# Weight loads of a two-direction Mamba and feed-forward kernel: cut into ten pieces and issued one large load at a time

## The chip, the cores and the metric
The kernel runs on the 8 cores of one Trainium2 chip. Each core takes 2 of the 16 sequences (256 tokens of 128 channels), with all the weights; the cores exchange nothing. The metric is the device time of the slowest core in microseconds.

## What is computed
Float32 throughout. `_mamba` runs forwards and, with other weights, backwards over each sequence; then a ternary feed-forward of hidden width 512.

```python
def _mamba(x, in_w, conv_w, conv_b, xproj_w, dt_w, dt_b, Alog, Dp, out_w):
    xz = x @ in_w.T
    xi, z = jnp.split(xz, 2, axis=-1)                    # 256 inner channels each
    u = silu(causal_conv4(xi) + conv_b)
    x_dbl = u @ xproj_w.T                                # dt (8), B (16), C (16)
    delta = jax.nn.softplus(dt @ dt_w.T + dt_b)
    dA = jnp.exp(delta * -jnp.exp(Alog)); dBu = delta * Bm * u
    h = dA * h + dBu                                     # scan over 256 tokens, 16 states
    y = sum_n(h * Cm) + u * Dp
    return y * jax.nn.silu(z) @ out_w.T

x = x + ln(affine_ln(concat(mamba_fw + x, flip(mamba_bw + xb)) @ proj_w.T + proj_b))   # x: ln(x)
h = jax.nn.silu(_tlin(x, w1_w, w1_s)) * _tlin(x, w2_w, w2_s)
h = gelu(_tlin(h, h1_w, h1_s)); h = gelu(_tlin(h, h2_w, h2_s))
x = x + ln(_tlin(h, w3_w, w3_s))
```

## The kernel before
**Engines and order.** Each engine has its program written out by hand as a list of steps in `ORDER` (line 68); `take` in each engine's block issues them in that order and waits on semaphores for what a step needs. `f0` and `f1` are the front parts (norm, projections, convolution, delta) of a core's two sequences, `b0`, `b1`, `b2` the back parts (output projection, norms, feed-forward): b0 the whole first sequence, b1 and b2 the halves of the second.

**The scan.** `TILES` (line 59) lists ten tiles (sequence, q, first token, tokens); q is 0, 1 for the forward direction and 2, 3 for the backward one, 128 channels each. Tiles 0 to 3 are the first sequence; 4 and 5 the first halves of the second sequence's forward channels, 6 and 7 its backward ones, 8 and 9 the second halves of the forward ones. A tile has four units of 32 channels times 4 groups of states on 128 partitions, 40 units in all. For unit u:
- ACT makes `decay{u}` (line 661), exp of delta times A, from delta_rep (the first four units from PSUM instead).
- PE makes `dbu{u}` (line 960), delta times B times u, as 64 small matmuls for a unit of 256 tokens; two PSUM buffers, so it waits for scan u-2.
- DVE runs `scan{u}` (line 895, or 888 for second halves).
- POOL multiplies by C (line 521, `prod`), for which it waits for c_rep at the first unit of a direction.
- PE sums over the states (`sums`, lines 973 and 979), DVE gates with silu(z) (`gate`, line 826).
Scan u of tile n waits until `sums` of tile n-2 is done. On PE, `f1:bt1` (line 1050, 64 matmuls) stands between dbu16 and dbu17.

**What SP moves.** All transfers are issued by SP, in order; its list is `ORDER["sp"]` (line 117), behind 14 loads of small weights.
- `c{s}{d}` stores the rows of C to device memory (line 393), `cl{s}{d}` loads them back, repeated on the partitions, as c_rep: four issues of 128 KB (line 400).
- `dstore{s}{g}` stores delta of a group of channels, four issues (line 409), after the `mark` step of DVE or POOL.
- `rep{n}` loads delta_rep for tile n, four issues of 128 KB (line 421). There are two buffers (NREP), so it waits until the decays of tile n-2 are done. ACT waits for all four at decay 4n. Tile 2 and 3 need dstore02, 4 and 5 (and 8 and 9) dstore10, 6 and 7 dstore12.
- `affine` loads three rows of 64 KB, `ffn_in` w1_t and w2_t (256 KB each), `ffn_h1` and `ffn_h2` h1_t and h2_t (1 MB each, 8 KB a partition), all on semaphore w_ffn. PE reads them from step b0:a2 on (line 1088), after dbu31.

Between these SP waits only for the data that a transfer needs, never for a load in front of it.

Of the kernel before, what the change touches and what calls it, by code (L numbers as in the profile page):

```python
# [24 lines left out]
NJ, DW = 4, 32  # L25
# [13 lines left out]
NREP = 2  # L39
# [10 lines left out]
def steps(text):  # L50
# [66 lines left out]
    "sp": steps("c00 ffn_h2 cl00 dstore01 rep1 dstore02 c01 rep2 cl01 affine ffn_in rep3 c10 dstore10 rep4 ffn_h1 c11 "  # L117
                 "rep5 cl10 dstore12 cl11 rep6 rep7 rep8 rep9 out0 out1 out2"),
}
PE_ORDER = ORDER["pe"]  # L120
WARM = 5
# [101 lines left out]
def build(nc, x, w, out):  # L223
# [8 lines left out]
    with ExitStack() as ctx:  # L232
# [153 lines left out]
        @block.sync  # L386
        def _(sp):
            def load(dst, src, s_):
                sp.dma_start(dst, src).then_inc(s_, 16)

            def c_store(s, d):
                done(sp, "act", f"f{s}:xd{d}")
                sp.dma_start(c_dram[s, d], XD[RANK + NS:RANK + 2 * NS, s, d, :]).then_inc(c_out[s][d], 16)

            def c_load(s, d):

                sp.wait_ge(c_out[s][d], 16)
                for j in range(NJ):
                    rows = c_dram[s, d].rearrange("(m j) l -> j m l", j=NJ)[j:j + 1]
                    sp.dma_start(CR[DW * j:DW * (j + 1), s, d, :, :],  # L400
                                 rows.to_broadcast([DW, NK, L])).then_inc(c_in[s][d], 16)

            def delta_store(s, g):

                group = [t for t in GROUPS[s] if t[0] == g][0]
                q = slice(g, group[-1] + 1)
                done(sp, "dve" if s == 0 and g < DT else "pool", f"f{s}:mark{g}")
                for r in range(NR):
                    sp.dma_start(delta_dram[s, q, :, r].rearrange("q p l -> p q l"),
                                 DEL[DW * r:DW * (r + 1), s, q, :]).then_inc(delta_out[s][g], 16)  # L410

            def rep_load(n):

                s, q, _, _ = TILES[n]
                group = [g for g in GROUPS[s] if q in g][0]
                sp.wait_ge(delta_out[s][group[0]], 16 * NR)
                if n >= NREP:

                    sp.wait_ge(dA_ready, (n - NREP + 1) * NR)
                for j in range(NJ):  # L420
                    sp.dma_start(REP[DW * j:DW * (j + 1), n % NREP, :, :],
                                 delta_dram[s, q]) \
                        .then_inc(rep_in[n % NREP], 16)

            load(XT[:, 0, :, :], x_seq[0], x_in[0])
            load(n_in[:, 0, :], w["in_t"][:, 0, 0:DI], w_in[0])
            load(tap_rows[:, :], w["taps"].rearrange("a d (k c) -> (a d k) c", k=TAPS), w_taps)
            load(cols[:, :], w["columns"], w_cols)
            sp.wait_ge(padded, 2)
            load(xpT[:, :, 0:RANK + 2 * NS], w["xproj_t"], w_front)  # L430
            load(dtT[0:RANK, :, :], w["dt_t"], w_front)
            load(AR[:, :, :], w["a_log"], w_alog)
            load(n_in[:, 1, :], w["in_t"][:, 1, 0:DI], w_in[1])
            load(XT[:, 1, :, :], x_seq[1], x_in[1])
            load(zT[:, :, :].rearrange("p (d t) c -> p d (t c)", d=2), w["in_t"][:, :, DI:2 * DI], w_z)
            load(n_out, w["out_w"], w_comb)
            load(PT, w["proj_t"], w_comb)
            load(w3row[:, :], w["w3_s"].to_broadcast([128, C]), w_w3)
            load(w3T[:, :, :], w["w3_t"], w_w3)
            def out_store(b):  # L440
                s, ts = BACKS[b]
                done(sp, "dve", f"b{b}:res_d")
                t = slice(ts[0], ts[-1] + 1)
                sp.dma_start(out_seq[s][:, t, :], X1[:, s, t, :]).then_inc(out_done, 16)

            def take(step):
                if step == "affine":
                    load(lnw[:, :], w["ln_w"].to_broadcast([128, C]), w_affine)
                    load(lnb[:, :], w["ln_b"].to_broadcast([128, C]), w_affine)
                    load(pb[:, :], w["proj_b"].to_broadcast([128, C]), w_affine)  # L450
                elif step == "ffn_in":
                    load(w1T[:, :], w["w1_t"], w_ffn)
                    load(w2T[:, :], w["w2_t"], w_ffn)
                elif step == "ffn_h1":
                    load(h1T[:, :, :], w["h1_t"], w_ffn)
                elif step == "ffn_h2":
                    load(h2T[:, :, :], w["h2_t"], w_ffn)
                elif step[:3] == "rep":
                    rep_load(int(step[3:]))
                elif step[:3] == "out":  # L460
                    out_store(int(step[3:]))
                else:
                    {"c": c_store, "cl": c_load, "dstore": delta_store}[step[:-2]](int(step[-2]), int(step[-1]))

            for step in ORDER["sp"]:
                take(step)
            sp.wait_ge(out_done, 16 * len(BACKS))
# [441 lines left out]
        def _(pe):  # L909
# [73 lines left out]
            def take(step):  # L983
# [101 lines left out]
                    pe.wait_ge(gated, (NQ, len(TILES) - 2, len(TILES))[s])  # L1085
                    i_ = combine(s, [1], False, True) if s == 2 else combine(s, range(NQ), True, True)
                elif kind in ("a", "b"):
                    pe.wait_ge(w_ffn, 64)
                    done(pe, "act", f"{st}:xT")
                    if s == 2:  # L1090

                        pe.wait_ge(scan_done, ALL_UNITS)
                        pe.wait_ge(gated, len(TILES))
                    i_ = mm(o, {"a": w1T, "b": w2T}[kind][:, 128 * n:128 * (n + 1)], X2T[:, BACKS[int(step[1])][0], columns(step)],  # L1094
                            start=True, stop=True)
                elif kind in ("h1_", "h2_"):
                    w_, src = {"h1_": (h1T, FA[BACKS[s][0]]), "h2_": (h2T, FG[BACKS[s][0]])}[kind]
                    made, of = {"h1_": ("dve", "mul"), "h2_": ("act", "gelu1_")}[kind]
                    done(pe, made, *(f"{st}:{of}{k}" for k in range(HT)))
                    for k in range(HT):  # L1100
                        i_ = mm(o, w_[:, k, 128 * n:128 * (n + 1)], src[:, k, columns(step)], start=(k == 0), stop=(k == HT - 1))  # L1101
                elif kind == "w3":
                    done(pe, "pool", "w3")
                    for k in range(HT):
                        done(pe, "act", f"{st}:gelu2_{k}")
                        for i, t in enumerate(BACKS[s][1]):
                            i_ = mm(o[:, C * i:C * (i + 1)], FA[BACKS[s][0]][:, k, 128 * t:128 * (t + 1)], w3T[:, k, :],  # L1107
                                    start=(k == 0 and i == 0), stop=(k == HT - 1 and i == len(BACKS[s][1]) - 1))
# [65 lines left out]
```

## Time and profile before

| | |
|---|---|
| median of 3 runs | 181.46 us (181.34 to 183.14) |
| the profiled execution | 182.04 us |
| its span, slowest core (5) | 180.3 us (cores 172.8 to 180.3) |
| PE busy | 147.0 us, 82% |
| DVE busy | 135.8 us, 75% |
| ACT busy | 127.4 us, 71% |
| POOL busy | 89.9 us, 50% |
| moved by DMA | 13.05 MB, 72 GB/s in the mean |

The span runs from the first to the last instruction of one core. Times in the rows below are us from that core's first instruction. Busy shares are averages over stages: to about 45 us the first sequence starts up, to about 145 us scans run, then PE does the feed-forward. "issue" names idle time for which the profile shows nothing that was waited for.

### The profile page before, as it was taken

The numbers are of one execution on the slowest core, as the hardware profiler recorded it, in microseconds if no ns is written. First come the engines' busy times: TensorE is split into PE (matmuls) and PEld (weight loads), VectorE is DVE, ScalarE is ACT, GpSimd is POOL, SyncE is SP. The second block draws the span as 40 slices with busy tenths as digits, with TensorE's granted clock in tenths as the row PEclk, the third lists the DMA queues.
The fourth block names the chain that finished last, engine by engine and source line by source line (L and its number), as shares of the span: only waits on it lengthen the run. The fifth ranks groups of instructions, "written<-read, shape, count | busy, mean of one in ns | idle before, by whom it ended". The sixth has DMA issues, their size and how long they took to land.

```text
span 180.3 us, 7871 instructions; the slowest of 8 cores (172.8 to 180.3 us)
## 1 busy us (share of the span) xinstructions
PE 147.0 (82%) x3404; PEld 116.5 (65%) x3404; DVE 135.8 (75%) x233; ACT 127.4 (71%) x297; POOL 89.9 (50%) x80
## 2 busy tenths in 40 slices
PE   7984499879950899765399796889999999999990
PEld 7863377646640776534348564646678789999990
DVE  2799989999993499995248999999989882602134
ACT  3337766999999378956407999989976578087560
POOL 6000206339599078895470779879926820210002
PEclk9999969999997599999759999999999999999999
DMA  3663911502445400289551333003000000000001
GB/s 70 122 176 105 214 42 35 119 5 62 140 114 173 96 7 4 58 208 293 127 148 45 93 105 109 20 4 120 4 2 4 4 0 0 4 0 2 4 0 58
DMA packets 9443, 13.05 MB, mean 72 GB/s; under 512 B 2288, under 2 KB 7480, under 8 KB 9152
## 3 DMA queue, kind: packets, MB, share of 16 engines
q1 hardware_dynamic: 9408, 12.55, 27.0%
q8 instruction: 27, 0.44, 1.0%
q14 instruction: 8, 0.07, 0.2%
HBM read 11.29 MB, written 1.25 MB: 70 GB/s over the span
## 4 chain that ended last, share of the span: by engine, by line
PE 40%; DVE 13%; issue 8%; ACT 3%; DVEq 0%; ACTq 0%
PE bank L1101 12%; DVE prod L895 8%; PE dbu L960 7%; PE y L979 5%; PE bank L1094 3%; PE dbu L1101 3%; ACT decays L661 3%; PE y L973 2%; PE bank L1060 2%; PE bank L1107 1%; DVE b_on_diagonals L807 1%; DVE normed L712 1%; PE y L1101 1%; PE bank L933 1%; PE dbu L1094 1%
## 5 line engine op out<-in xcount | busy, mean ns | idle before, releaser
L521 POOL TENSOR_TENSOR prod<-prod,c_rep 128x1024 f32<-128x1024 f32 (+1 forms) x38 | 74.6, 1980 | 19.9 <-DVE prod L895 18.6
L895 DVE TENSOR_TENSOR_SCAN prod<-decays,dbu 128x1024 f32<-128x1024 f32 (+1 forms) x32 | 63.3, 2006 | 12.0 <-PE dbu L960 9.8
L661 ACT ACTIVATE decays<-delta_rep,a_rep 128x256 f32<-128x256 f32 (+1 forms) x144 | 53.2, 449 | 5.9 <-DMA delta_rep<-delta_rows 3.6
L960 PE MATMUL dbu<-b_on_diagonals,du_t 64*32 64x128 f32 x2048 | 41.5, 291 | 11.0 <-issue 5.8
L960 PEld LDWEIGHTS dbu<-b_on_diagonals,du_t 64*32 64x32 f32 x2048 | 31.6, 112 | 20.5 <-issue 10.9
L476 POOL TENSOR_TENSOR rstd<-var_eps,minus_half 128x1 f32<-128x1 f32 (+1 forms) x9 | 5.2, 580 | 50.4 <-DVE var_eps L705 50.4
L548 ACT ACT_TABLE_LOAD x20 | 25.7, 1283 | 1.1 <-PEq L1163 0.7
L1101 PE MATMUL bank<-ffn_of_sequence,h_t 128*128 128x128 f32 (+1 forms) x128 | 22.5, 329 | 0.0
L1101 PEld LDWEIGHTS bank<-ffn_of_sequence,h_t 128*128 128x128 f32 x128 | 19.1, 191 | 2.2 <-issue 0.6
L979 PE MATMUL y<-prod,fold 128*32 128x256 f32 (+1 forms) x320 | 17.4, 359 | 2.5 <-issue 1.7
L979 PEld LDWEIGHTS y<-prod,fold 128*32 128x32 f32 x320 | 10.1, 117 | 8.5 <-issue 3.8
L625 ACT ACTIVATE du_t<-bank 128x512 f32<-128x512 f32 x8 | 4.7, 588 | 12.9 <-PE bank L1060 12.9
L888 DVE TENSOR_TENSOR_SCAN prod<-decays,state_between_stretches,dbu 128x128 f32<-128x128 f32 x32 | 12.5, 455 | 0.4 <-ACT decays L661 0.4
L794 DVE SCALAR_TENSOR_TENSOR u<-bank,tap_columns,u 128x255 f32<-128x255 f32 (+2 forms) x24 | 11.6, 482 | 0.9
L691 DVE BATCH_NORM_STATS2 stats<-bank 128x6 f32<-128x128 f32 x15 | 4.0, 290 | 9.4 <-PE bank L1107 8.1
L1060 PE MATMUL bank<-ident,du 128*32 128x128 f32 x256 | 9.0, 285 | 2.2 <-DVE du L773 2.0
L1060 PEld LDWEIGHTS bank<-ident,du 128*32 128x32 f32 x256 | 7.1, 115 | 4.4 <-DVE du L773 2.1
L807 DVE TENSOR_TENSOR b_on_diagonals<-two_small_idents,bank 128x2048 f32<-128x2048 f32 x4 | 9.1, 2268 | 0.0
L647 ACT ACTIVATE ffn_of_sequence<-bank,columns 128x256 f32<-128x256 f32 (+1 forms) x8 | 2.8, 419 | 8.3 <-PE bank L1101 8.3
L485 POOL TENSOR_TENSOR du<-delta,u 128x512 f32<-128x512 f32 x3 | 3.8, 1272 | 9.3 <-DVE delta L770 9.3
L1050 PE MATMUL bank<-xproj_t,u 128*32 128x8 f32 x256 | 3.2, 179 | 5.3 <-issue 4.5
L661 ACT ACTIVATE decays<-bank,a_rep 128x256 f32<-128x256 f32 x16 | 6.1, 489 | 2.0 <-PE bank L1040 2.0
(116 smaller groups left out, 207.4 us busy)
## 6 DMA issues: line engine op xcount, KB each, us to landing
delta_rep<-delta_rows SPq DMA_DIRECT2D x36, 128.0 KB, 3.0
h_t<-in_h_t_dram SPq DMA_DIRECT2D x2, 1024.0 KB, 8.4
c_rep<-c_rows SPq DMA_DIRECT2D x16, 128.0 KB, 5.2
w_t<-in_w_t_dram SPq DMA_DIRECT2D x3, 256.0 KB, 8.1
delta_rows<-delta SPq DMA_DIRECT2D x12, 64.0 KB, 2.1
x_tok<-in_x_dram SPq DMA_DIRECT2D x2, 128.0 KB, 3.0
in_t<-in_in_t_dram SPq DMA_DIRECT2D x2, 128.0 KB, 2.7
z_t<-in_in_t_dram SPq DMA_DIRECT2D x1, 256.0 KB, 6.7
```

The costliest lines, as they stand in the source:

```text
L521: nc.gpsimd.tensor_tensor(state(u), state(u), CR[:, s, d, :, l:l + n], ALU.mult).then_inc(pool_prod_ready, 1)
L548: nc.scalar.add_instruction(mybir.InstLoadActFuncSet(act_func_set_id=TABLES[of], name=nc.get_next_instruction_name(), engine=nc.scalar.eng ...
L661: i_ = act_fn(decays(u)[:, n * k:n * (k + 1)], delta_, ACT.Exp, scale=AR[:, NR * q + r, k:k + 1])
L794: i_ = nc.vector.scalar_tensor_tensor(u_[:, to], x_[:, of], tap_cols[:, t, d, k:k + 1], u_[:, to], ALU.mult, ALU.add)
L807: nc.vector.tensor_tensor(DG[:, n, :, :, :].rearrange("p g m t -> p (g m) t"), eyes[:, :].rearrange("p (a t) -> p a t", a=1).to_broadcast(by),
L888: i_ = nc.vector.tensor_tensor_scan(state(u)[:, k, :], decays(u)[:, t], dbu(u)[:, t], HS[:, NR * q + r, k:k + 1], ALU.mult, ALU.add)
L895: nc.vector.tensor_tensor_scan(h_, a_, b_, 0.0, ALU.mult, ALU.add).then_inc(scan_done, 1)
L960: i_ = mm(o, DUT[rows, q, g, DW * r:DW * (r + 1)], DG[rows, d, g, j:NS // 2:NJ, :], start=True, stop=True)
L979: i_ = mm(Y[DW * r:DW * (r + 1), 0, 0:n], fold[:, :], part(PR[:, i % 2, r, :, :], n)[:, k, :], start=False, stop=(k == NK - 1))
L1060: i_ = mm(o[DW * i:DW * (i + 1), 128 * g:128 * (g + 1)], DU[:, n, GT * g + DW * i % GT:][:, 0:DW], ident[:, :], start=True, stop=True)
L1094: i_ = mm(o, {"a": w1T, "b": w2T}[kind][:, 128 * n:128 * (n + 1)], X2T[:, BACKS[int(step[1])][0], columns(step)], start=True, stop=True)
L1101: i_ = mm(o, w_[:, k, 128 * n:128 * (n + 1)], src[:, k, columns(step)], start=(k == 0), stop=(k == HT - 1))
```

## The change
In the profile's line numbers, after it the loads of c_rep stand on line 401, dstore on 410 and delta_rep on 423.

```diff
-    "sp": steps("c00 ffn_h2 cl00 dstore01 rep1 dstore02 c01 rep2 cl01 affine ffn_in rep3 c10 dstore10 rep4 ffn_h1 c11 "
-                 "rep5 cl10 dstore12 cl11 rep6 rep7 rep8 rep9 out0 out1 out2"),
+    "sp": steps("c00 cl00 ffn0 ffn1 ffn2 dstore01 rep1 ffn3 dstore02 c01 rep2 cl01 affine rep3 c10 ffn4 ffn5 ffn6 ffn7 "
+                 "ffn8 ffn9 dstore10 rep4 c11 rep5 cl10 dstore12 cl11 rep6 rep7 rep8 rep9 out0 out1 out2"),
...
                 sp.wait_ge(c_out[s][d], 16)
+                one_at_a_time(c_in[s][d], 16 * NJ)
...
                     sp.wait_ge(dA_ready, (n - NREP + 1) * NR)
+                one_at_a_time(rep_in[n % NREP], 16 * NJ * ((n + 1) // NREP))
...
+            in_flight = []
+
+            def one_at_a_time(landed, count):
+
+                if in_flight:
+                    sp.wait_ge(*in_flight.pop())
+                in_flight.append((landed, count))
+
+            def ffn_load(i):
+
+                one_at_a_time(w_ffn, 16 * (i + 1))
+                if i < 2:
+                    load((w1T, w2T)[i][:, :], w[("w1_t", "w2_t")[i]], w_ffn)
+                else:
+                    k = (i - 2) % HT
+                    load((h1T, h2T)[(i - 2) // HT][:, k, :], w[("h1_t", "h2_t")[(i - 2) // HT]][:, k, :], w_ffn)
...
-                elif step == "ffn_in":
-                    load(w1T[:, :], w["w1_t"], w_ffn)
-                    load(w2T[:, :], w["w2_t"], w_ffn)
-                elif step == "ffn_h1":
-                    load(h1T[:, :, :], w["h1_t"], w_ffn)
-                elif step == "ffn_h2":
-                    load(h2T[:, :, :], w["h2_t"], w_ffn)
+                elif step[:3] == "ffn":
+                    ffn_load(int(step[3:]))
...
-                    pe.wait_ge(w_ffn, 64)
+                    pe.wait_ge(w_ffn, 16 * (2 + 2 * HT))
```

The weights now come as `ffn0` to `ffn9`: w1, w2, four pieces of h1 and four of h2, 256 KB each (2 KB a partition). `one_at_a_time` makes SP wait, ahead of each load of c_rep, delta_rep or a piece, until the one that it issued before has landed whole. The stores, the affine rows and the first 14 loads don't take part. Only SP's list and one count in PE's wait differ.

SP's list in the middle of the program, from rep3 to rep5, before: w_t is w1 and w2, delta_rows the store of delta, h_t is h1 or h2; a semaphore behind "waits" is what SP waits for ahead of that issue.

```order
L421 DMA delta_rep<-delta_rows 32x1024 [waits dA_ready,delta_out0_2]
L421 DMA delta_rep<-delta_rows 32x1024 x3
L393 DMA c_rows<-x_dbl 16x256 [waits act_f1]
L409 DMA delta_rows<-delta 32x2x256 [waits pool_f1]
L409 DMA delta_rows<-delta 32x2x256 x3
L421 DMA delta_rep<-delta_rows 32x1024 [waits dA_ready,delta_out1_0]
L421 DMA delta_rep<-delta_rows 32x1024 x3
L389 DMA h_t<-in_h_t_dram 128x2048
L393 DMA c_rows<-x_dbl 16x256 [waits act_f1]
L421 DMA delta_rep<-delta_rows 32x1024 [waits dA_ready,delta_out1_0]
L421 DMA delta_rep<-delta_rows 32x1024 x3
L400 DMA c_rep<-c_rows 32x4x256 [waits c_out1_0]
```

And now, the same stretch:

```order
L423 DMA delta_rep<-delta_rows 32x1024 [waits c_in0_1,dA_ready,delta_out0_2]
L423 DMA delta_rep<-delta_rows 32x1024 x3
L393 DMA c_rows<-x_dbl 16x256 [waits act_f1]
L389 DMA h_t<-in_h_t_dram 128x512 [waits rep_in1]
L389 DMA h_t<-in_h_t_dram 128x512 [waits w_ffn] x5
L410 DMA delta_rows<-delta 32x2x256 [waits pool_f1]
L410 DMA delta_rows<-delta 32x2x256 x3
L423 DMA delta_rep<-delta_rows 32x1024 [waits w_ffn,dA_ready,delta_out1_0]
L423 DMA delta_rep<-delta_rows 32x1024 x3
L393 DMA c_rows<-x_dbl 16x256 [waits act_f1]
L423 DMA delta_rep<-delta_rows 32x1024 [waits rep_in0,dA_ready,delta_out1_0]
L423 DMA delta_rep<-delta_rows 32x1024 x3
```

h1's one large load behind rep4 is gone, six pieces stand ahead of dstore10, each behind a wait for w_ffn (the first for rep3's landing), and rep4, rep5 and cl10 have a wait for the landing in front of them.

At the start of SP's list, the place of the other large load and of the first pieces:

```order
 L393 DMA c_rows<-x_dbl 16x256
-L389 DMA h_t<-in_h_t_dram 128x2048
-L400 DMA c_rep<-c_rows 32x4x256 x4
-L409 DMA delta_rows<-delta 32x256 x4
-L421 DMA delta_rep<-delta_rows 32x1024 x4
-L409 DMA delta_rows<-delta 32x2x256 x4
+L401 DMA c_rep<-c_rows 32x4x256 x4
+L389 DMA w_t<-in_w_t_dram 128x512 x2
+L389 DMA h_t<-in_h_t_dram 128x512
+L410 DMA delta_rows<-delta 32x256 x4
+L423 DMA delta_rep<-delta_rows 32x1024 x4
+L389 DMA h_t<-in_h_t_dram 128x512
+L410 DMA delta_rows<-delta 32x2x256 x4
```

h2's large load ahead of c_rep is gone; w1, w2 and the first piece of h1 stand between cl00 and dstore01, the second piece between rep1 and dstore02.

## Rows read from the trace of the kernel before

**Rows 1.** All cores: us from first to last instruction, granted TensorE clock.
```profile
core 0: 172.8 us, clock 0.969
core 2: 180.1 us, clock 0.943
core 5: 180.3 us, clock 0.951
```

**Rows 2.** DMA queues of core 5: packets, MB, share of 16 engines.
```profile
q8 instruction: 27, 0.44, 1.0%
```

**Rows 3.** Timeline of PE, core 5: start, us, operation, [idle before <-releaser].
```profile
59.44 2.93 PE L960 MATMUL dbu<-b_on_diagonals,du_t 64*32 64x128 f32 x97 [5.25 <-issue]
```

**Rows 4.** Timeline of PE, core 0, 42 to 70 us.
```profile
66.69 1.07 PE L960 MATMUL dbu<-b_on_diagonals,du_t 64*32 64x128 f32 x54 [1.96 <-issue]
```

**Rows 5.** Timeline of PE, core 5, the f1:bt1 matmuls.
```profile
83.25 0.64 PE L1050 MATMUL bank<-xproj_t,u 128*32 128x8 f32 x54
88.41 0.33 PE L1050 MATMUL bank<-xproj_t,u 128*32 128x8 f32 x10 [4.52 <-issue]
```

**Rows 6.** Timeline of PE, core 0, the same matmuls.
```profile
81.02 0.33 PE L1050 MATMUL bank<-xproj_t,u 128*32 128x8 f32 x10 [3.83 <-issue]
```

**Rows 7.** Busy us by stage, core 5; then granted clock, DMA share, GB/s.
```profile
64.00:77.00 13.00, 11.46 (x447) 8.30 (x444) 13.00 (x10) 12.16 (x26) 11.14 (x7) 1.00 0.09 24
77.00:88.00 11.00, 5.18 (x204) 3.32 (x190) 7.45 (x7) 7.15 (x19) 7.83 (x4) 0.98 0.95 241
88.00:95.00 7.00, 6.59 (x130) 4.06 (x133) 2.44 (x3) 0.00 (x0) 4.42 (x7) 0.55 0.44 124
```

**Rows 8.** Timeline of ACT, core 5: decay16.
```profile
82.58 1.28 ACT L661 ACTIVATE decays<-delta_rep,a_rep 128x128 f32<-128x128 f32 x4 [3.62 <-DMA delta_rep<-delta_rows]
```

**Rows 9.** Timeline of ACT, core 2: decay16 and decay24.
```profile
81.24 1.28 ACT L661 ACTIVATE decays<-delta_rep,a_rep 128x128 f32<-128x128 f32 x4 [0.44 <-DMA delta_rep<-delta_rows]
102.18 2.09 ACT L661 ACTIVATE decays<-delta_rep,a_rep 128x256 f32<-128x256 f32 x5
```

**Rows 10.** Timeline of ACT, core 0: decay16.
```profile
75.53 1.26 ACT L661 ACTIVATE decays<-delta_rep,a_rep 128x128 f32<-128x128 f32 x4
```

**Rows 11.** Timeline of SP's DMA issues, core 2: dstore01, rep2, dstore10, rep4.
```profile
29.72 1.70 SPq L409 DMA_DIRECT2D delta_rows<-delta  x4
45.01 1.72 SPq L421 DMA_DIRECT2D delta_rep<-delta_rows  x4
70.57 1.75 SPq L409 DMA_DIRECT2D delta_rows<-delta  x4
75.61 1.70 SPq L421 DMA_DIRECT2D delta_rep<-delta_rows  x4
```

**Rows 12.** Timeline of SP's DMA issues, core 5: dstore10, rep4.
```profile
71.40 2.48 SPq L409 DMA_DIRECT2D delta_rows<-delta  x4
75.22 1.71 SPq L421 DMA_DIRECT2D delta_rep<-delta_rows  x4
```

**Rows 13.** Line 421, core 5, rep6: issues (ns, first and last us), time to landing.
```profile
L421 SPq DMA_DIRECT2D delta_rep<-delta_rows x4: 317/416/419, 97.5 to 98.8; - x4
DMA to landing us min/median/max: 2.4/2.7/2.8
```

**Rows 14.** Line 421, core 5, rep1 (first and last issue 31.8 and 33.1).
```profile
DMA to landing us min/median/max: 2.4/3.3/3.8
```

**Rows 15.** Line 400, core 5, cl11.
```profile
L400 SPq DMA_DIRECT2D c_rep<-c_rows x4: 424/434/462, 91.1 to 92.5; - x4
DMA to landing us min/median/max: 2.6/2.8/2.9
```

**Rows 16.** Line 400, core 2, cl11.
```profile
L400 SPq DMA_DIRECT2D c_rep<-c_rows x4: 432/432/1286, 90.8 to 93.1; - x4
DMA to landing us min/median/max: 2.8/3.2/4.1
```

**Rows 17.** Line 389, core 5, x_tok, the first load of all.
```profile
DMA to landing us min/median/max: 2.4/2.4/2.4
```

## The prediction

> **What bounds the kernel now.** I read the cores first. They differ far more than the work does: core 5 spans 180.3 us and core 2 180.1, core 0 only 172.8 [rows 1]. The profiled execution took 182.04 us with its slowest core at 180.3, so 1.7 us lie around the span, and it is 0.6 above the median of 181.46. The slowest core counts, so the question is what core 0 is spared.
>
> The chain of waits names no transfer after 64 us. It names PE work, DVE scans and pieces called issue, idle time with no releaser. The PE timeline shows those pieces. On core 5 PE stands still for 5.25 us inside the dbu matmuls until 59.44 [rows 3]; core 0's longest such pause in 45 to 75 us is 1.96 [rows 4]. A second stop lies inside the f1:bt1 matmuls (line 1050): 4.52 us on core 5 and 3.83 on core 0, both with exactly ten of them left [rows 5, 6]. The stages say what delays them: in 64 to 77 us the DMA engines are 0.09 busy and PE runs on, in 77 to 88 they are 0.95 busy and the second stop falls there [rows 7]. Behind it PE's granted clock is 0.55 in 88 to 95, mostly the lower level, 1.2 GHz [rows 7], so that a stop costs more than its length.
>
> The same pile of transfers shows once more: ACT waits 3.62 us on core 5 for delta_rep before decay16, which starts at 82.58; on core 2 at 81.24, on core 0 at 75.53 [rows 8 to 10]. From decay24 on core 2 (102.18) to its span's end at 180.05 are 77.9 us [rows 1, 9]. I read decay24 to the end as a fixed tail: scans, then the feed-forward part on PE, in which the change touches nothing, as every weight has long landed.
>
> **The change, part by part.** It removes the two 1 MB loads and the 512 KB of w1 and w2 from where they collide with delta_rep and c_rep, and adds no engine work: SP gets three more instructions. Bytes stay the same. What it adds is order: nine groups that were issued back to back now each wait for the landing of the one in front.
>
> *What is freed.* With at most 512 KB in flight the fetches should no longer queue behind 1.5 MB. The 5.25 us stop should fall to what core 0 shows, the second to under 2 us and not to nothing: PE ran the 54 matmuls in front of it in 0.64 us [rows 5], so that it comes to the end of its instructions there faster than elsewhere. Alone that would put every core at or under core 0's 172.8.
>
> The Trainium skill (Runtime: NRT & Kernel Launch, Instruction fetch mechanics) says that the sequencer refills 16 KiB blocks of 256 instructions over a DMA queue of its own, and that this cost is mostly hidden. The block size agrees with the trace; "hidden" does not agree with 4.52 us at the same instruction on two cores. By that rule this term would be zero.
>
> *What is put in its place.* SP now is a chain. I follow it on core 2, the latest of the slow ones, from delta_rep's rep2, issued at 45.01 [rows 11], which still waits for the same marks and decays. Its links:
> - A delta_rep load of four issues: first to last issue 1.3 us, then 2.8 to landing, 4.1 us alone on core 5 [rows 13]; rep1 needed 1.3 + 3.8 = 5.1 [rows 14]. I take 4.3, near the lone case, since nothing else is in flight now.
> - A c_rep load: 1.4 + 2.9 = 4.3 us on core 5, 2.3 + 4.1 = 6.4 on core 2, where its issues stalled behind a store [rows 15, 16]. I take 4.8.
> - The delta store dstore10 up to the issue of rep4: 3.8 us on core 5, 5.0 on core 2 [rows 11, 12]. I take 4.2.
> - One 256 KB piece. No row shows one alone. From below, the 128 KB of x_tok, the first load of all, landed after 2.4 us [rows 17]; from above, 512 KB of delta_rep in four issues took 4.1 [rows 13]. I take 2.8, nearer the lower end: most of 2.4 is not transfer, and one issue is spent instead of four.
>
> The Trainium skill (DMA: Bandwidth & Descriptors, Anatomy of one DMA) gives a fit, for the GpSimd path, of 2.0 us fixed plus bytes over 436 GB/s. An estimate from it is 2.6 us for a piece, 1 us less over five, and a link's time mostly fixed; that speaks against cutting a load into pieces that wait for each other.
>
> Sum on core 2, from 45.0: rep2 4.3, cl01 4.8, rep3 4.5 (three small loads of the affine step stand ahead of it), so ffn4 goes out at 58.6. Five waits of 2.8 and an issue of 0.4 make 14.4: ffn9 is issued at 73.0, past the 70.57 at which dstore10 could go before [rows 11]. Then dstore10 4.2 and rep4 4.3 bring decay16 to 81.5 (81.24 before), rep5 4.3, cl10 4.8, cl11 4.8, rep6 4.3: 99.7. Ten hand-overs of 0.05, an estimate, make 100.2 for decay24 instead of 102.18. Plus the tail of 77.9 that is 178.1 against 180.3 for the slowest core, 2.2 less. From the median, 181.46 - 2.2 = **179.3 us**.
>
> *What is hidden.* ffn0 to ffn2 go out after cl00 and ahead of dstore01, which was issued at 29.72 [rows 11]. From cl00 to ffn2's issue are 4.8 + 2 x 2.8 = 10.4 us, so cl00 has to go out by 19.3 us, and all it needs is c00's landing; beyond it each us delays rep1 and decay4 by one. ffn3 fits ahead of dstore02. The store dstore12 is queued behind the issue of cl10 and waits for POOL's mark after scan16 anyway. The last weights land by about 76 us and are first read after 120: the larger count in PE's wait costs nothing. Behind the pieces stands dstore10, for which ACT's decay16 waits, then DVE's scan16 and PE's dbu18. So the time that PE wins at its stops is mostly lost again as waiting: the SP chain becomes the bound of 45 to 100 us on every core, and evens them out.
>
> **The rivals.**
> - *The links are short (A).* All at the lower ends: 4.1, 4.3 and 3.8, pieces of 2.4. The chain is then 2 x 4.1 + 4.3 (rep2, rep3, cl01) + 12.4 + 3.8 + 3 x 4.1 + 2 x 4.3 + 0.5 = 50.1, decay24 at 95.1, the span 173.0, the time 174.2. For it: nothing else is in flight, and PE's stops are gone, so that core 0's pace is open to all. Against it: the fetch packets still share the engines, and only the best rows show these ends.
> - *The links are long (B), slower than before.* Place: ffn4 to ffn9 ahead of dstore10. Each 0.1 us of a piece costs 0.5 us. At 2.8 + 2.2/5 = 3.24 us a piece the gain is gone, at 3.6 the kernel is 1% slower, and at the upper bound of 4.1 it takes 179.3 + 6.5 = 185.8. For it: eight cores read the same pieces at once, fetch packets stand in between, and decay16 already lies at 81.5, later than core 2's 81.24. Against: 4.1 us is the price of twice the bytes and four issues.
> - *PE's stops stay (C).* If they have another cause than the transfers in flight, decay16 at 81.5 is followed by the same 20.9 us to decay24 as on core 2 (102.18 - 81.24) and the tail: 180.3, no change, 181.5. For it: the packet row shows sizes, not when a fetch was asked for. Against it: 0.09 and 0.95 [rows 7]. The refill rule of the Trainium skill (same page and section as above) is on its side, and the trace, as said, is not.
>
> **How the numbers follow.** The chain as summed has 0.47, with its own range 177 to 182: a total error of some 2.5 us over eleven links. A has 0.22, B 0.21, C 0.10. The range reaches toward 174.2 and 185.8, less a tenth at each end: 174.5 to 184.5. A measurement of this kernel tells about 1% from no change, bounds 179.65 and 183.3. Faster: A and over half of the first case, 0.48. Slower: B beyond 3.6 us a piece and a little of the first case, 0.20. The rest, 0.32, is within 1%.
>
> **What would show it.** Cores nearer to each other than 172.8 to 180.3; no issue pause of PE above 2.5 us in 50 to 95; SP idle before each piece until DMA, with 2.8 us from one piece to the next; dstore10 issued at about 73 because of the pieces and not of the mark; decay16 waiting for delta_rep on every core, core 0 included; rep6 issued when cl11 lands, near 96, and decay24 at its landing. Pieces over 3.2 us apart, or a stop of 4 us left at line 1050, would make the forecast wrong; so would decay24 reached by engine work with rep6 already landed.

## The result, and the profile after

| | before | after |
|---|---|---|
| median | 181.59 us (4 runs) | 189.95 us (4 runs) |
| the profiled execution | 182.04 us | 189.11 us |
| span, slowest core | 180.3 us (core 5) | 187.3 us (core 4) |
| spans of the cores | 172.8 to 180.3 us | 182.2 to 187.3 us |

The change makes the kernel slower: the ratio is 1.0406, with a 95% interval of 1.032 to 1.0492. I had said 179.3 us with a range of 174.5 to 184.5, so the time is outside the range and on the other side of no change. It is the side of rival B, but beyond its price. The ratio leaves out executions in which the cores of one half of the chip ran longer at a lower granted clock than the others; the medians in the table hold all of them.

The cores of the kernel after, against [rows 1]:

```profile
core 0: 183.7 us, clock 0.920
core 2: 187.0 us, clock 0.903
core 4: 187.3 us, clock 0.936
core 5: 185.1 us, clock 0.933
```

All eight are later, also those that were early, and they are nearer to each other: 5.1 us apart instead of 7.5.

The chain that ended last, from the page of the profile: shares of the span, first by engine, then by line.

```profile
PE 39%; DMA 23%; DVE 18%; SPq 8%; issue 7%; POOL 4%; ACT 0%; DVEq 0%
PE bank L1115 12%; DMA h_t<-in_h_t_dram 9%; DMA delta_rep<-delta_rows 7%; DVE prod L909 6%; PE dbu L974 6%; DMA c_rep<-c_rows 4%; DVE u L808 3%; SPq L423 3%; PE bank L1108 3%; DMA delta_rows<-delta 3%; PE dbu L1115 3%; PE bank L1129 3%; POOL prod L535 3%; PE y L993 2%; SPq L410 2%
```

Before, this chain named no transfer after 64 us. Now transfers hold 23% of it and SP's issuing 8%: the pieces 9%, delta_rep 7%, c_rep 4%, the delta store 3%. This is SP's chain of loads, as forecast. How long did each transfer take? The page's DMA issues of the kernel after (operation, count, size of one, median us from issue to landing):

```profile
delta_rep<-delta_rows SPq DMA_DIRECT2D x36, 128.0 KB, 2.7
c_rep<-c_rows SPq DMA_DIRECT2D x16, 128.0 KB, 2.8
h_t<-in_h_t_dram SPq DMA_DIRECT2D x8, 256.0 KB, 3.2
w_t<-in_w_t_dram SPq DMA_DIRECT2D x3, 256.0 KB, 3.0
```

Each single transfer is quick: before, c_rep had a median of 5.2 us and w_t of 8.1. Only now every load waits for the one in front of it, so that these times add up. SP's timeline on core 4, the slowest (start, length from the first issue to the last, operation, count):

```profile
45.44 3.05 SPq L423 DMA_DIRECT2D delta_rep<-delta_rows  x4
50.65 3.01 SPq L401 DMA_DIRECT2D c_rep<-c_rows  x4
53.70 0.43 SPq L389 DMA_DIRECT2D lnw<-in_ln_w_dram  x1
...
56.05 1.73 SPq L423 DMA_DIRECT2D delta_rep<-delta_rows  x4
...
62.84 17.48 SPq L389 DMA_DIRECT2D h_t<-in_h_t_dram  x6
80.36 2.77 SPq L410 DMA_DIRECT2D delta_rows<-delta  x4
86.60 1.71 SPq L423 DMA_DIRECT2D delta_rep<-delta_rows  x4
...
90.69 1.95 SPq L423 DMA_DIRECT2D delta_rep<-delta_rows  x4
95.03 1.74 SPq L401 DMA_DIRECT2D c_rep<-c_rows  x4
96.81 3.25 SPq L410 DMA_DIRECT2D delta_rows<-delta  x4
101.10 1.73 SPq L401 DMA_DIRECT2D c_rep<-c_rows  x4
105.41 4.86 SPq L423 DMA_DIRECT2D delta_rep<-delta_rows  x6
```

dstore10 goes out at 80.36 (70.57 and 71.40 in [rows 11, 12]), because six pieces stand ahead of it. ACT's decays on the same core, against [rows 8 to 10]:

```profile
90.67 1.28 ACT L675 ACTIVATE decays<-delta_rep,a_rep 128x128 f32<-128x128 f32 x4 [12.11 <-DMA delta_rep<-delta_rows]
...
109.50 2.90 ACT L675 ACTIVATE decays<-delta_rep,a_rep 128x256 f32<-128x256 f32 x7 [2.57 <-DMA delta_rep<-delta_rows]
```

decay16 waits 12.11 us for rep4 and starts at 90.67 (82.58 and earlier before), decay24 starts at 109.50 as rep6 lands. From there to the span's end are 77.8 us; before it was 77.9.

PE on the kernel after, core 2 and then core 4, against [rows 3 to 6]:

```profile
61.57 0.68 PE L1074 MATMUL bank<-ident,du 128*32 128x128 f32 x12 [4.20 <-issue]
```

```profile
82.59 0.26 PE L1064 MATMUL bank<-xproj_t,u 128*32 128x8 f32 x10 [0.95 <-issue]
...
93.25 1.11 PE L974 MATMUL dbu<-b_on_diagonals,du_t 64*32 64x128 f32 x32 [9.80 <-DVE prod L909]
```

The second stop (the same ten matmuls of f1:bt1) has shrunk from 4.52 on core 5 to 0.95 us on core 4, and to 2.05 at most. The first has not gone: core 2 still stands for 4.20 us, here behind the matmuls of `bank<-ident,du`. And 9.80 us of plain waiting stand behind the second, since dbu18 needs scan16, which needs decay16.

Windows of core 4 (busy us of PE, PE's loads, DVE, ACT, POOL; granted clock, DMA share, GB/s), against [rows 7]:

```profile
62.00:80.00 18.00, 16.06 (x536) 11.19 (x534) 15.04 (x11) 14.08 (x29) 13.41 (x8) 0.93 0.26 77
80.00:95.00 15.00, 4.25 (x188) 2.77 (x180) 3.54 (x6) 4.33 (x13) 2.73 (x3) 0.67 0.39 109
```

While the pieces come one by one, the DMA engines are 0.26 busy, and from 80 to 95 us everything waits: PE is busy for 4.25 us of 15, and its granted clock falls to 0.67 in the mean, so part of the time at 1.2 GHz. The DMA engines were 0.95 busy in 77 to 88 us before; now they are 0.39 busy in 80 to 95, although the path that sets the end runs through transfers.

### The profile page after: what moved, and what is told of

It reads as the page before. It is cut to its first block, busy times and chain, and to the rows that moved or that the text cites. A ratio compares the mean times of both kernels' runs of the same rounds, so it can differ in the third digit from the quotient of the medians.

```text
span 187.3 us, 7881 instructions; the slowest of 8 cores (182.2 to 187.3 us)
## 1 busy us (share of the span) xinstructions
PE 147.7 (79%) x3404; PEld 116.7 (62%) x3404; DVE 136.1 (73%) x233; ACT 127.5 (68%) x297; POOL 89.9 (48%) x80
## 4 chain that ended last, share of the span: by engine, by line
PE 39%; DMA 23%; DVE 18%; SPq 8%; issue 7%; POOL 4%; ACT 0%; DVEq 0%
PE bank L1115 12%; DMA h_t<-in_h_t_dram 9%; DMA delta_rep<-delta_rows 7%; DVE prod L909 6%; PE dbu L974 6%; DMA c_rep<-c_rows 4%; DVE u L808 3%; SPq L423 3%; PE bank L1108 3%; DMA delta_rows<-delta 3%; PE dbu L1115 3%; PE bank L1129 3%; POOL prod L535 3%; PE y L993 2%; SPq L410 2%
## 5 line engine op out<-in xcount | busy, mean ns | idle before, releaser
L974 PE MATMUL dbu<-b_on_diagonals,du_t 64*32 64x128 f32 x2048 | 39.9, 285 | 17.9 <-DVE prod L909 15.1
L974 PEld LDWEIGHTS dbu<-b_on_diagonals,du_t 64*32 64x32 f32 x2048 | 30.4, 110 | 27.2 <-DVE prod L909 19.0
L490 POOL TENSOR_TENSOR rstd<-var_eps,minus_half 128x1 f32<-128x1 f32 (+1 forms) x9 | 5.2, 583 | 50.8 <-DVE var_eps L719 50.8
L1074 PE MATMUL bank<-ident,du 128*32 128x128 f32 x256 | 10.4, 301 | 4.8 <-issue 2.6
L1074 PEld LDWEIGHTS bank<-ident,du 128*32 128x32 f32 x256 | 7.9, 121 | 7.3 <-issue 4.2
L606 ACT ACTIVATE u<-u,columns 128x256 f32<-128x256 f32 x8 | 4.0, 505 | 4.7 <-DVE u L808 4.7
```

What stands on the lines that cost most here:

```text
L974: i_ = mm(o, DUT[rows, q, g, DW * r:DW * (r + 1)], DG[rows, d, g, j:NS // 2:NJ, :], start=True, stop=True)
L1074: i_ = mm(o[DW * i:DW * (i + 1), 128 * g:128 * (g + 1)], DU[:, n, GT * g + DW * i % GT:][:, 0:DW], ident[:, :], start=True, stop=True)
```

## The experiments

Ratios are to the kernel before, on the same chip, with 95% intervals.

**1. No waits.** Is it SP's waits, or the new places of the weight loads? The changed kernel with `one_at_a_time` doing nothing:

```diff
             def one_at_a_time(landed, count):
 
-                if in_flight:
-                    sp.wait_ge(*in_flight.pop())
-                in_flight.append((landed, count))
+                return
```

> The changed kernel with its ten pieces in their places, but SP no longer waits for the landing of the load in front. Chain theory (the time is the sum of load landings that SP waits for, 45 to 109 us): without the waits dstore10 goes out when its mark is there, 66 to 71 us, decay16 starts at 76 to 82 instead of 86.5 to 90.7, and the time is 176 to 182 us. Place theory (the six pieces ahead of dstore10 cost by themselves, by filling the queues, whoever waits): 187 to 190 us, decay16 still near 88. PE's first stop should come back to 3 to 6 us by either, as 1.5 MB are in flight at 55 us.

Measured: 181.50 us, ratio 0.9992 (0.995 to 1.0033). The waits are the whole loss. decay16 is back at 77.5 to 84.8 on the eight cores. On core 4:

```profile
77.48 1.27 ACT L673 ACTIVATE decays<-delta_rep,a_rep 128x128 f32<-128x128 f32 x4
```

PE's second stop is short here too, 2.33 us on core 5, with six pieces in flight at once in place of one large load:

```profile
83.59 0.26 PE L1062 MATMUL bank<-xproj_t,u 128*32 128x8 f32 x10 [2.33 <-issue]
```

So moving the loads forward already shortens that stop, and yet the time stays. PE's first stop is up to 4.60 us (core 1).

**2. The waits kept, the six pieces late.** ffn4 to ffn9 are issued behind rep8 instead of ahead of dstore10:

```diff
-c10 ffn4 ffn5 ffn6 ffn7 ffn8 ffn9 dstore10 rep4 c11 rep5 cl10 dstore12 cl11 rep6 rep7 rep8 rep9
+c10 dstore10 rep4 c11 rep5 cl10 dstore12 cl11 rep6 rep7 rep8 ffn4 ffn5 ffn6 ffn7 ffn8 ffn9 rep9
```

> The changed kernel with all its waits, ffn4 to ffn9 moved from ahead of dstore10 to between rep8 and rep9. Chain theory: about 17.6 us of pieces leave the chain; dstore10 then goes at its mark (about 68), decay16 at 77 to 80, and the five links rep4, rep5, cl10, cl11, rep6 of 4.2 to 6 us put decay24 at 96 to 99, so 174 to 179 us. If instead the waits on delta_rep and c_rep alone are what costs, decay24 stays over 103 and the time over 182.

Measured: 194.16 us, ratio 1.0579 (1.0493 to 1.0664). The expected time was missed, its first half was not: decay16 lies at 75 to 80 and decay24 at 96 to 99.8, some 10 us earlier than after the change. But PE asks for all ten weights when it comes to the feed-forward of the first sequence, at about 115 to 118 us, and they were not there. The slowest core's row:

```profile
L1107 PE MATMUL bank<-x_t,w_t 128*128 128x256 f32 (+1 forms) x32 | 7.9, 395 | 17.8 <-DMA h_t<-in_h_t_dram 17.8
```

The row's end names a wait of 17.8 us for h_t. I had taken the time by which the weights must be there for later than it is: a load can be too late as well as too early, and here a move off the chain turned the one into the other.

**3. No waits, all ten pieces late** (two behind rep7, four behind rep8, four behind rep9), with the function of experiment 1. It is also a test of what makes PE's first stop, since no weight is issued before 94.9 us.

> No waits for landings, and all ten pieces moved behind rep7 (two behind rep7, four behind rep8, four behind rep9). Chain theory together with the reading that big loads hold up PE's instruction fetches and delta_rep: PE's stops at 54 to 59 and in the line of f1:bt1 shrink to under 2.5 us, decay16 at 74 to 78 on all cores, and 170 to 176 us. If the stops have another cause than the big loads they stay over 3.5 us and the time is 179 to 182.

Measured: 186.58 us, ratio 1.0243 (1.0161 to 1.0326). decay16 is at 76.3 to 79.6 on all cores. The loss is the same wait as in experiment 2, 7.4 us. PE's first stop gets shorter without any weight load beside it, but stays: 1.9 to 2.9 us on five cores, under 1.5 on two, and on core 0:

```profile
58.80 3.23 PE L971 MATMUL dbu<-b_on_diagonals,du_t 64*32 64x128 f32 x108 [3.47 <-issue]
```

The experiment thus lies between its two theories: over 3.5 us on no core, under 2.5 not on all. It speaks against w1 and w2 as the only cause. Left at that place are c_rep, rep3 and the three affine rows between them.

**4. The waits alone,** on the order and the loads of before (ffn_in, ffn_h1 and ffn_h2 each behind a wait):

```diff
                 sp.wait_ge(c_out[s][d], 16)
+                one_at_a_time(c_in[s][d], 16 * NJ)
...
+                one_at_a_time(rep_in[n % NREP], 16 * NJ * ((n + 1) // NREP))
...
                 elif step == "ffn_h1":
+                    one_at_a_time(w_ffn, 64)
```

> The kernel before, its large loads whole and in their old places, with the waits alone put in (each load of c_rep, delta_rep and feed-forward weights waits for the one in front). Chain theory: the 1 MB load behind rep4 (6.7 to 9.2 us to landing) now stands in front of rep5, cl10, cl11 and rep6: decay24 at 104 to 109, 182 to 188 us. If waits cost nothing because the loads would share the engines anyway, 180 to 182 us.

Measured: 184.48 us, ratio 1.0145 (1.0083 to 1.0208). SP's timeline on core 4 holds a price that was missing, that of a 1 MB load waited for alone:

```profile
80.26 0.35 SPq L389 DMA_DIRECT2D h_t<-in_h_t_dram  x1
80.66 0.43 SPq L393 DMA_DIRECT2D c_rows<-x_dbl  x1
85.20 1.69 SPq L423 DMA_DIRECT2D delta_rep<-delta_rows  x4
```

From its issue to that of rep5, which waits for it, are 4.94 us. On the eight cores it is 4.9 to 7.2, median 5.1. The change's four pieces for the same megabyte take four links.

**5 and 6. The affine rows early.** In 5 the kernel before with `affine` moved from between cl01 and ffn_in to behind cl00, where nothing waits; in 6 the same move in the kernel of experiment 1.

```diff
-    "sp": steps("c00 ffn_h2 cl00 dstore01 rep1 dstore02 c01 rep2 cl01 affine ffn_in rep3 c10 dstore10 rep4 ffn_h1 c11 "
+    "sp": steps("c00 ffn_h2 cl00 affine dstore01 rep1 dstore02 c01 rep2 cl01 ffn_in rep3 c10 dstore10 rep4 ffn_h1 c11 "
```

> The kernel before with one move: the three small affine loads (64 KB each, one row of 512 bytes repeated on 128 partitions) go out right behind cl00 instead of between cl01 and the weights. Affine theory (their 384 packets of 512 bytes hold up PE's fetch and delta_rep at 50 to 60 us): PE's first stop at 54 to 60 us, 1.6 to 5.5 us by core, falls under 1.5 us everywhere, 177 to 180 us. Weight theory (w1 and w2 with rep3 hold it up): the stop stays and the time is 181 to 183.

> The ten pieces in their places, no waits for landings, affine right behind cl00. Against e1_no_waits (181.5) it changes affine alone. Affine theory: the stop at 57 us goes on all cores, 176 to 179. Weight theory: six pieces of 1.5 MB in flight at 55 us keep it, 180 to 183.

Measured: 183.77 us in 5 beside 182.28 for the kernel before, no interval, so undecided; 187.04 us in 6, ratio 1.0236 (1.0158 to 1.0313). Neither is in the range of either theory. In 5 PE's first stop is over 1.4 us on one core only (1.50), though w1 and w2 still stand there. But a new one appears at 27 to 31 us, behind the new place of the rows. Core 0:

```profile
30.97 0.67 PE L960 MATMUL dbu<-b_on_diagonals,du_t 64*32 64x128 f32 x13 [3.11 <-issue]
```

and there the rows take this long to land:

```profile
L389 SPq DMA_DIRECT2D lnw<-in_ln_w_dram x1: 440/440/440, 18.6 to 18.6; - x1
...
DMA to landing us min/median/max: 8.7/9.8/9.9
```

decay4, at 35.8 to 38.5 us in the kernel before, starts at 39.0 to 44.6. Three loads of 64 KB are in flight for almost 10 us, and PE stands still behind them at their new place too. The 1 MB of h2 is in flight beside them in 5, but not in 7 and 8 below, where they take 2.9 to 9.5 us and the stop is there as well. In 6 the first stop stays, 2.45 to 4.91 us, although the rows are gone: there the six pieces are all in flight at once behind rep3. So either pile can make that stop.

**7. Pieces in the idle stretches.** No waits ahead of c_rep and delta_rep, pieces wait only for the piece before; two pieces behind cl00, four behind c10, four behind rep8; affine still early. PE waits for six weights at the first feed-forward layers and for all ten at the third.

```diff
+    "sp": steps("c00 cl00 affine ffn0 ffn1 dstore01 rep1 dstore02 c01 rep2 cl01 rep3 c10 ffn2 ffn3 ffn4 ffn5 dstore10 rep4 c11 rep5 cl10 dstore12 cl11 rep6 rep7 rep8 ffn6 ffn7 ffn8 ffn9 rep9 out0 out1 out2"),
...
-                one_at_a_time(c_in[s][d], 16 * NJ)
...
-                one_at_a_time(rep_in[n % NREP], 16 * NJ * ((n + 1) // NREP))
```

> No waits on delta_rep or c_rep; a piece waits only for the piece before it. Affine, w1 and w2 lie behind cl00, h1 in four pieces behind c10, h2 in four behind rep8, and PE asks for h2 only at its first use. Chain theory: nothing that the scans need stands behind a landing wait except dstore10 behind the h1 pieces, which end at about 64 us, ahead of its mark; stops of PE shrink: decay16 at 74 to 79, decay24 at 93 to 97, 171 to 177 us. If removing the large loads from 77 us gives nothing, decay16 stays near 80 and the time near 181.

Measured: 179.95 us, ratio 0.9859 (0.978 to 0.9938). PE's first stop (53 to 62 us in the kernel before), 5.25 us in [rows 3], is on none of the eight cores over 1.5 us, also not on core 5, where decay4 isn't late (37.63): neither the affine rows nor more than 256 KB of weights are in flight there. The affine rows cost at the start what they spared, core 4:

```profile
42.41 1.69 ACT L672 ACTIVATE decays<-delta_rep,a_rep 128x256 f32<-128x256 f32 x4
```

**8. The changed kernel with the affine rows early** and all waits.

> The changed kernel as it is, with affine moved behind cl00. Chain theory with affine as the reason for the long rep3 link (6.3 us in the mean against 4.5 forecast): rep3 lands 2 to 3 us earlier, the pieces, dstore10 and decay16 follow by as much, 186 to 188 us instead of 189.95. If the rep3 link is long by itself, no change, 189 to 191.

Measured: 193.64 us, ratio 1.0594 (1.0512 to 1.0677): PE's first stop is gone here too, on all cores, but decay4 starts at 39.6 to 43.4, and with the chain behind it that delay is paid in full. That moving the rows would win time in the changed kernel was wrong.

**9. Experiment 7 with the affine rows back** between cl01 and rep3.

```diff
-c00 cl00 affine ffn0 ffn1 dstore01 rep1 dstore02 c01 rep2 cl01 rep3 c10
+c00 cl00 ffn0 ffn1 dstore01 rep1 dstore02 c01 rep2 cl01 affine rep3 c10
```

> The seventh run's kernel (pieces placed in the stretches where the DMA engines were idle, waits only between pieces) with the three affine rows back in their place between cl01 and rep3. Theory that the affine rows hold up whatever stands beside them: decay4 is back at 37 to 38 us (37.6 to 43.6 there), PE's first stop at 54 to 60 us is back at 2.5 to 5 us on the cores that were slow, decay16 at 75 to 82, and the time is 176 to 180 us. Rival, that w1 and w2 were what held rep3 and the fetch: they are gone from 50 us here, so no core shows a stop over 2.5 us at 54 to 60, decay16 starts by 77 on all cores and the time is 173 to 175.5.

Measured: 178.73 us, ratio 0.9744 (0.967 to 0.9818), better than both kernels; the intervals of 7, 9 and 10 overlap, so that their order is open. Core 4, the slowest:

```profile
37.31 1.71 ACT L672 ACTIVATE decays<-delta_rep,a_rep 128x256 f32<-128x256 f32 x4 [1.02 <-issue]
...
78.53 1.26 ACT L672 ACTIVATE decays<-delta_rep,a_rep 128x128 f32<-128x128 f32 x4
```

decay4 is back at 37. PE's first stop is back too, 3.66 us on core 0, which again speaks for the affine rows. That it costs less than the late start is not shown beyond the intervals.

**10. The affine rows behind c10,** two pieces there, two behind rep6 and rep7.

> The same, with the affine rows behind c10 and only two pieces there, the other two behind rep6 and rep7. Affine theory: at 58 to 68 us nothing is waited for but dstore10, at 70, so the rows cost nothing there: decay4 at 37 to 38, no stop of PE over 2.5 us at 54 to 60, decay16 at 75 to 78, 172 to 176 us. Rival: the stop at 54 to 60 us comes from rep3 and PE's own pace through its instructions and stays, decay16 at 77 to 83 and 178 to 181 us.

Measured: 180.48 us, ratio 0.9842 (0.9768 to 0.9915). I had thought of c10 as an issue at 58 us; without waits ahead of rep3 it goes out at 50. Core 5:

```profile
50.09 0.42 SPq L392 DMA_DIRECT2D c_rows<-x_dbl  x1
50.55 0.42 SPq L388 DMA_DIRECT2D lnw<-in_ln_w_dram  x1
...
52.96 7.73 SPq L388 DMA_DIRECT2D h_t<-in_h_t_dram  x2
```

So the rows moved only from ahead of rep3 to behind it, the first stop is up to 5.07 us on this core, and the run tells nothing between its theories.

**11. Three loads of 512 KB** in place of the six pieces ahead of dstore10, all waits kept. This prices a link.

```diff
-                    k = (i - 2) % HT
-                    load((h1T, h2T)[(i - 2) // HT][:, k, :], w[("h1_t", "h2_t")[(i - 2) // HT]][:, k, :], w_ffn)
+                    h, k, m = ((0, 0, 1), (0, 1, 2), (0, 2, 4), (1, 0, 2), (1, 2, 4))[i - 2]
+                    load((h1T, h2T)[h][:, k:m, :], w[("h1_t", "h2_t")[h]][:, k:m, :], w_ffn)
```

> The changed kernel with three pieces of 512 KB in place of the six of 256 KB ahead of dstore10; all waits kept. If most of a piece's 3.1 to 3.4 us is a fixed time to landing, three of 512 KB take 4.0 to 4.5 us each, 12 to 13.5 us from ffn4's issue to the last landing instead of about 20, decay16 comes 6 to 7 us earlier (80 to 84) and the time is 182 to 184.5 us. If it is the bytes, 256 KB at the rate that eight cores share, three of them take 6 us and more each and the time stays at 188 to 191 us.

Measured: 181.77 us, ratio 0.9918 (0.9873 to 0.9963). The list of SP and PE's count (7 loads instead of 10) follow. Half the number of links gives back the whole loss. Core 4, in an execution of 184.48 us:

```profile
62.00 9.07 SPq L389 DMA_DIRECT2D h_t<-in_h_t_dram  x3
71.12 1.90 SPq L410 DMA_DIRECT2D delta_rows<-delta  x4
75.56 1.99 SPq L423 DMA_DIRECT2D delta_rep<-delta_rows  x4
```

First to last of the loads is 9.07 us instead of 17.48 for the same 1.5 MB. Over the eight cores it is 8.91 instead of 17.07 in the mean; less the last issue, 0.34, that is two links of 4.28 against five of 3.35.

**12. Pieces wait, nothing else does:** the changed kernel without the two waits ahead of c_rep and delta_rep.

> The changed kernel without the waits ahead of c_rep and delta_rep; the pieces still wait for each other, six of them ahead of dstore10. If the six pieces are what costs, they run from 56 or 58 us to about 75 to 78, dstore10 goes out at 74 to 76, decay16 is at 83 to 86 and the time is 185 to 187 us. If it is the waits ahead of delta_rep and c_rep that cost (about 3 us by the run with the waits alone), dstore10 is no later than its mark allows, decay16 at 78 to 83 and the time is 181 to 183 us.

Measured: 182.87 us, ratio 1.0002 (0.9954 to 1.0051). Core 4:

```profile
53.30 21.46 SPq L389 DMA_DIRECT2D h_t<-in_h_t_dram  x6
74.80 2.78 SPq L409 DMA_DIRECT2D delta_rows<-delta  x4
79.10 2.34 SPq L421 DMA_DIRECT2D delta_rep<-delta_rows  x4
81.50 0.41 SPq L393 DMA_DIRECT2D c_rows<-x_dbl  x1
82.01 3.03 SPq L421 DMA_DIRECT2D delta_rep<-delta_rows  x4
```

The same six pieces wait for each other and cost nothing in the end, as they start at 53.30 instead of 62.84: rep2, cl01, affine and rep3 no longer wait in a row ahead of them. Behind them rep4 and rep5 follow each other at once, and rep6 is issued at 94.56 (93.88 on core 4 of the kernel before, 105.41 after the change): dstore10 and decay16 are late, but the delay is gone by rep6. decay24 is at 101.13 on this core. The measured time lies at the second theory's, but decay16, 81.5 to 85.8 on the eight cores, is nearer to the first's. So the parts don't add: piece waits alone 0%, the waits alone on the old loads (experiment 4) 1.5%, both 4.1%. Each alone leaves slack that takes up the delay; both together use it and go beyond. For the pieces the slack is the stretch up to rep6, as said; for the waits it is argued, since experiment 4 has other loads at other places, and the changed kernel with waits ahead of c_rep and delta_rep alone was not run.

## Why the prediction was wrong

**Most of the mechanism held.** SP's chain became the bound from 45 to 109 us, the cores came nearer, PE's stop at f1:bt1 went from 4.5 to about 1 us (2.05 at most), decay16 waited for delta_rep on every core, core 0 included, dstore10 went out late because of the pieces and not of the mark, rep6 was issued when cl11 landed, decay24 started at rep6's landing, and the tail stayed the same. Experiment 1 shows that the waits are the loss. Two of the signs that were to speak against the forecast came: pieces over 3.2 us apart, and a pause of PE above 2.5 us in 50 to 95 us, the first stop.

**What failed is the sum of the links.** Core 4's timeline against the terms, each from one issue to the next load's:

| link | forecast | core 4 | more |
|---|---|---|---|
| rep2 | 4.3 | 5.21 | 0.9 |
| cl01 with affine | 4.8 | 5.40 | 0.6 |
| rep3 | 4.5 | 6.79 | 2.3 |
| six pieces and the issue | 14.4 | 17.52 | 3.1 |
| dstore10 | 4.2 | 6.24 | 2.0 |
| rep4 | 4.3 | 4.09 | -0.2 |
| rep5 | 4.3 | 4.34 | 0.0 |
| cl10 | 4.8 | 6.07 | 1.3 |
| cl11 | 4.8 | 4.31 | -0.5 |
| rep6 | 4.3 | 4.09 | -0.2 |

The sum is 64.06 us (45.44 to 109.50) instead of 55.2, hand-overs included. The start was 0.4 later, the tail 0.1 shorter: 178.1 + 8.9 + 0.4 - 0.1 = 187.3, the span. The other 1.5 us between 179.3 and 189.95 lie outside it: the profiled execution before was 0.6 above its median, the one after 0.8 below. Three steps of the forecast are in this:
- *A piece at 2.8 us.* It is 3.43 on core 4, 3.35 in the mean of eight, past the break-even point of 3.24 that rival B names. I chose the lower end from a 128 KB load at the very start, when little else ran; and "most of 2.4 is not transfer" was right but led me only to a small piece price, not to the thought that five such fixed times are the cost. This term is a third of the error.
- *"Nothing else is in flight now".* It was the reason for taking the small ends of [rows 13 to 16] everywhere, and it is wrong. Beside rep3 are the affine rows, beside cl10 the store dstore12, and PE's fetches go on. Those links, dstore10 and the two first missed by 7.1 us together; the lone ones (rep4, rep5, cl11, rep6) were right to half a us. SP's ten more instructions in the trace (six issues and four waits), which the prediction counts as three, cost nothing beside these terms.
- *The range.* It took only the piece to its bound. The high ends that the rows did hold, 5.1 for rep1 [rows 14] and 6.4 for a c_rep load [rows 16], were not in it, and the case "long links" was priced as if the other ten were known. With rep2 and rep3 at 5.1 and cl01 and cl10 at 6.4 the upper end is 0.8 + 0.6 + 2 x 1.6 = 4.6 us higher, 189.1: still short of 189.95, but beside it. From B's own 185.8 it is 190.4, past it.

Rival B has the right place, but only a part of the price; A and C are out. C's claim that PE's stops stay is true of the first stop, but for another reason than it gives, and it did not set the time.

**The first stop.** I put it down to 1.5 MB of weights and expected it to fall to 1.96 us; after the change it is up to 4.20. It entered no term of the sum, as the chain was to be the bound, so this step missed without moving the time.

What the stops are, the traces do show. In the 14 kernels PE pauses 225 times for over 1.4 us between 25 and 95 us at places that lie a multiple of 256 of its instructions apart. Before each of these pauses ends, one 16 KB packet of the queue "instruction" has come in, 1.05 to 1.76 us ahead of the next matmul or weight load. (The other 116 pauses of that length lie at seven places, nearly all where PE waits for another engine's work.) A packet that starts as PE stops and takes about 1 us so makes a pause of some 2.4 us, an estimate from these figures; one that starts late or comes slowly makes a longer one. Core 5 of the kernel before stands from 54.19 to 59.44. The DMA engines in 54.2 to 56.7 us, then the packet in 56.5 to 57.7:

```profile
DMA packets 126, 0.07 MB, mean 30 GB/s; under 512 B 8, under 2 KB 117, under 8 KB 126
q1 hardware_dynamic: 126, 0.07, 9.4%
...
q8 instruction: 1, 0.02, 4.7%
```

The engines are 9.4% busy. What they move are the affine rows: their 384 packets of 512 bytes take 0.03 us each, but are spread from 50.8 to 57.0, and the first packets of w1 and w2 and the instructions come at their end. Core 7, which stands from 57.2 to 61.9, in 57.3 to 59.1:

```profile
q1 hardware_dynamic: 151, 0.38, 94.6%
```

Here the rows are through, and the engines are full with w1, w2 and delta_rep. So rows or a pile of weights can hold the instructions up, as experiments 5 and 6 say. The stop is gone on all cores only without either (7 and 8). I read the bytes in flight, and the rows' 0.19 MB seemed nothing beside 1.5. The price of 5.25 us was thus no gain that this change could bring.

**The price of a transfer, and of a refill.** From experiments 4 and 11 a load that is waited for alone takes 3.35 us for 256 KB, 4.28 for 512 KB and about 5.1 for 1 MB: 0.93 us for the second 256 KB, and so some 2.4 us (3.35 - 0.93) that don't depend on the size, an estimate; the step to 1 MB, 0.8 us for 512 KB more, would put it higher. The Trainium skill (DMA: Bandwidth & Descriptors, Anatomy of one DMA) gives, for the GpSimd path, 2.0 us fixed plus bytes over 436 GB/s. The estimate of 2.6 us for a piece from it is 0.75 below what was measured here, where SP issues and eight cores load, and its direction, most of a small load's time is fixed, holds. On the refill, the Trainium skill (Runtime: NRT & Kernel Launch, Instruction fetch mechanics) speaks of blocks of 16 KiB, 256 instructions, and the traces agree. It says that their cost is mostly hidden, and experiment 7 shows that at the first stop, under 1.5 us; where loads pile up beside the refill, it isn't hidden, 2.9 to 5.25 us on seven cores of the kernel before.

## What to carry to other kernels

Where loads wait for each other, count the waits before the bytes: a wait costs the fixed time of a landing each, so cut a chained load into few parts (three of 512 KB lost nothing here, six of 256 KB 4.1%), and leave chained loads off the queue in front of a store or load that an engine waits for. Price each link with what is beside it in the same queue, and take all links of a chain to their high ends together for the range, as they share their cause. Waits that cost little each (0% and 1.5% here) may cost more together (4.1%).

A pile of transfers can hold up an engine's instructions; to find which, look at each load's time to landing, and at what the DMA engines move while the engine stands, and not at the bytes in flight.

## What the runs showed of the hardware that I had not expected

- A load of one 512-byte row to all 128 partitions, 64 KB, took 8.7 to 9.9 us to land at 18.6 us of the span in experiment 5, three times as long as 256 KB of weights, and PE stood still 3.11 us behind it. On core 0 of the kernel before, which has no first stop, the same loads took 2.7 to 4.1 us.
- 1 MB in one load took 5.1 us alone, only 1.7 more than 256 KB; before the change, in the crowd, the two such loads had a median of 8.4 us.
- PE's pauses without a releaser come at few fixed places of its program in all the kernels, a multiple of 256 instructions apart: mostly the dbu matmuls or those of `bank<-ident,du` at 53 to 62 us and the ten last matmuls of f1:bt1. One instruction packet ends 1.05 to 1.76 us before PE goes on. What is in flight decides how late it is.
- With little in flight such a pause can still be some 2 us: 1.96 us on core 0 of the kernel before [rows 4], with the DMA engines 9.0% busy in it.
